# Rotary embedding of q and k as three whole-width GpSimd operations, three projection buffers, and output tiles added by VectorE

## The diff under test

A rotation of q or k was two pairs of half-width products with an addition or subtraction behind each (six operations of 256 elements per partition). It becomes three operations of 512 elements: the whole copy times the cosine into `roped`, the copy times a signed sine in place, and `roped` plus the copy with its halves swapped. One operation is issued in each unit, in six of six units. `raw` gets three places in place of two, and the copies wait for the rotation three before. `sin` is stored four times as wide, with its sign. The output tiles are added to `res` by VectorE from PSUM, in place of ScalarE's copy to `ob` and GpSimd's addition; GpSimd adds the bias ahead of that, in unit 30, and the store waits for the sixth tile.

```diff
-        raw = m.sb("raw", [T, 2, HEADS, DH])
-        tmp = m.sb("tmp", [T, HEADS, DH // 2])
+        raw = m.sb("raw", [T, 3, HEADS, DH])
...
             def project(n, na, b, par, k, part):                      # ScalarE
                 act.wait_ge(pp_done, n + 1)
                 if part < 2:
-                    if not (isinstance(b, int) and b == 0 and k == 0):
-                        act.wait_ge(roped_ready, 2 * (NT * b + k) - 1 + part)
-                    nc.scalar.activation(raw[:, part].rearrange("p h c -> p (h c)"), pp[0:T, :], ACT.Copy,
+                    if not (isinstance(b, int) and b == 0 and 2 * k + part < 3):
+                        act.wait_ge(roped_ready, 2 * (NT * b + k) + part - 2)
+                    nc.scalar.activation(raw[:, (2 * k + part) % 3].rearrange("p h c -> p (h c)"), pp[0:T, :], ACT.Copy,
                                          scale=-SCALE if part == 0 else 1.0).then_inc(pp_act, 1)
...
-                        nc.scalar.activation(ob[:, x], po[0:T, 0:D], ACT.Copy).then_inc(out_evac, 1)
-                        act.wait_ge(out_evac, NT * (q - 1) + x + 1)
...
+                def add_tile(b, kind, k, at):                         # VectorE
+                    if kind == "v":
+                        return
+                    if k == 0:
+                        dve.wait_ge(res_biased, b + 1)
+                    dve.wait_ge(po_done, at + 1)
+                    nc.vector.tensor_tensor(res[:, k], po[0:T, 0:D], res[:, k], ALU.add).then_inc(out_evac, 1)
+                    dve.wait_ge(out_evac, NT * b + k + 1)
+                    dve.sem_inc(po_free, 1)
...
                     steps.get(2 * u, nothing)()
+                    for kind, x, tiles, at in po_uses(q, u, 0, first):
+                        add_tile(q - 1, kind, x, at)
                     if not first or u >= LAG:
                         lo(u - LAG)
+                    for kind, x, tiles, at in po_uses(q, u, 1, first):
+                        add_tile(q - 1, kind, x, at)
                     steps.get(2 * u + 1, nothing)()
...
-                nc.gpsimd.tensor_tensor(quarters(dst), x1, m0, ALU.mult)
-                nc.gpsimd.tensor_tensor(quarters(tmp[:]), x2, m1, ALU.mult).then_inc(rope_step, 1)
-                pool.wait_ge(rope_step, base + 1)
-                ins = nc.gpsimd.tensor_tensor(dst, dst, tmp[:], op)
-                ins.then_inc(rope_step, 1)
-                pool.wait_ge(rope_step, base + 2)
-                if third:
-                    pool.sem_inc(roped_ready, 1)
+                n, s = 2 * (NT * b + k) + part, (2 * k + part) % 3
+                x, out = raw[:, s], roped[:, par, k, part]
+                if op == 0:
+                    pool.wait_ge(pp_act, raw_count(b, k, part))
+                    c = cos[:, k].unsqueeze(1).to_broadcast([T, 4 * HEADS, DH // 4])
+                    nc.gpsimd.tensor_tensor(out.rearrange("p h (r c) -> p (h r) c", r=4),
+                                            x.rearrange("p h (r c) -> p (h r) c", r=4), c, ALU.mult).then_inc(cos_done, 1)
+                elif op == 1:
+                    pool.wait_ge(cos_done, n + 1)
+                    nc.gpsimd.tensor_tensor(x, x, sin[:, k].unsqueeze(1).to_broadcast([T, HEADS, DH]),
+                                            ALU.mult).then_inc(sin_done, 1)
+                else:
+                    pool.wait_ge(sin_done, n + 1)
+                    swapped = bass.AP(raw, s * HEADS * DH + DH // 2, [[3 * HEADS * DH, T], [DH, HEADS], [-(DH // 2), 2], [1, DH // 2]])
+                    halves_of = out.rearrange("p h (r c) -> p h r c", r=2)
+                    nc.gpsimd.tensor_tensor(halves_of, halves_of, swapped, ALU.add).then_inc(roped_ready, 1)
...
-                nc.gpsimd.tensor_tensor(res[:], res[:], ob[:], ALU.add).then_inc(res_step, 1)
...
-                    if u == 10 and not first:
-                        finish(q - 1)
+                    if u == 30:
+                        add_bias(q)
                     if more:
                         k, off = (u - 5) // 6, (u - 5) % 6
-                        if 0 <= k < NT and off < 4:
-                            rope(q + 1, 1 - par, k, off // 2, off % 2)
+                        if 0 <= k < NT:
+                            rope(q + 1, 1 - par, k, off // 3, off % 3)
```

More of the change, by code:

```diff
@@ L1697, in stage_attn @@
         b_o = m.sb("b_o", [T, D])
-        cos, sin = m.sb("cos", [T, NT, DH // 4]), m.sb("sin", [T, NT, DH // 4])
+        cos, sin = m.sb("cos", [T, NT, DH // 4]), m.sb("sin", [T, NT, DH])
         ident = m.sb("ident", [128, 128])
         xT = m.sb("xT", [D, L])
-        raw = m.sb("raw", [T, 2, HEADS, DH])
-        tmp = m.sb("tmp", [T, HEADS, DH // 2])
+        raw = m.sb("raw", [T, 3, HEADS, DH])
         roped = m.sb("roped", [T, 2, NT, 2, HEADS, DH])
@@ L1712, in stage_attn @@
         gate = m.sb("gate", [T, 2, NT, HEADS])
-        res, ob = m.sb("res", [T, NT, D]), m.sb("ob", [T, NT, D])
+        res = m.sb("res", [T, NT, D])
         sc = [m.ps(f"sc{s}") for s in range(2)]
@@ L1725, in stage_attn @@
         pp_done, pp_free, pp_act = m.sem("pp_done"), m.sem("pp_free"), m.sem("pp_act")
-        roped_ready, rope_step = m.sem("roped_ready"), m.sem("rope_step")
+        roped_ready, cos_done, sin_done = m.sem("roped_ready"), m.sem("cos_done"), m.sem("sin_done")
         gt_ready, ge_ready, gate_step, gate_ready = m.sem("gt_ready"), m.sem("ge_ready"), m.sem("gate_step"), m.sem("gate_ready")
-        res_step, stored = m.sem("res_step"), m.sem("stored")
+        res_biased, stored = m.sem("res_biased"), m.sem("stored")
         N_W = 7
@@ L1836, in store @@
             def store(b):
-                sp.wait_ge(res_step, 2 * b + 2)
+                sp.wait_ge(out_evac, NT * b + NT)
                 sp.dma_start(rows_of(h_out, b), res[:]).then_inc(stored, 16)
@@ L2035, in evac @@
                 def evac(kind, x, tiles, at):
-                    if kind == "v" and NT - 1 not in tiles:
+                    if kind == "o" or NT - 1 not in tiles:
                         return
                     act.wait_ge(po_done, at + 1)
[L2039 to L2045, removed]
-                        nc.scalar.activation(ob[:, x], po[0:T, 0:D], ACT.Copy).then_inc(out_evac, 1)
-                        act.wait_ge(out_evac, NT * (q - 1) + x + 1)
+                    hd, g = x // 2 % HEADS, x % 2
+                    nc.scalar.activation(oT[:, hd, g * H:(g + 1) * H], po[:, 0:H], ACT.Copy).then_inc(pv_done, 1)
+                    act.wait_ge(pv_done, GROUPS * q + x + 1)
                     act.sem_inc(po_free, 1)
@@ L2065, in turn @@
                             for kind, x, tiles, at in po_uses(q + 1, u - UNITS, place, False, True):
[L2066 to L2074, removed]
+                                evac(kind, x + GROUPS, tiles, at)
             turns(turn)(act)
@@ L2149, in turn @@
                     invert(UNITS - 1)
-                    for u in range(UNITS, UNITS + LAG):
-                        lo(u - LAG)
+                    for u in range(UNITS, UNITS + 8):
+                        for place in range(2):
+                            if place == 1 and u < UNITS + LAG:
+                                lo(u - LAG)
+                            for kind, x, tiles, at in po_uses(q + 1, u - UNITS, place, False, True):
+                                add_tile(q, kind, x, at)
             turns(turn)(dve)
@@ L2158, in _ @@
             pool.wait_ge(w_loaded, 16 * N_W)
[L2159 to L2174, removed]
-                    pool.wait_ge(pp_act, raw_count(b, k, part))
-                m0, m1, op, dst = ((c, s, ALU.subtract, out[:, :, 0:DH // 2]), (s, c, ALU.add, out[:, :, DH // 2:]))[third]
-                if third:
-                    pool.wait_ge(rope_step, base)
-                nc.gpsimd.tensor_tensor(quarters(dst), x1, m0, ALU.mult)
-                nc.gpsimd.tensor_tensor(quarters(tmp[:]), x2, m1, ALU.mult).then_inc(rope_step, 1)
-                pool.wait_ge(rope_step, base + 1)
-                ins = nc.gpsimd.tensor_tensor(dst, dst, tmp[:], op)
-                ins.then_inc(rope_step, 1)
-                pool.wait_ge(rope_step, base + 2)
-                if third:
-                    pool.sem_inc(roped_ready, 1)
@@ new lines, in rope @@
+            def rope(b, par, k, part, op):
+                n, s = 2 * (NT * b + k) + part, (2 * k + part) % 3
+                x, out = raw[:, s], roped[:, par, k, part]
+                if op == 0:
+                    pool.wait_ge(pp_act, raw_count(b, k, part))
+                    c = cos[:, k].unsqueeze(1).to_broadcast([T, 4 * HEADS, DH // 4])
[10 more added lines that the diff above has]
+                    nc.gpsimd.tensor_tensor(halves_of, halves_of, swapped, ALU.add).then_inc(roped_ready, 1)
@@ L2195, in _, with add_bias @@
                 for part in range(2):
[L2196 to L2201, removed]
+                    for op in range(3):
+                        rope(0, 0, k, part, op)
```

(18 more changed lines are left out.)

## The program it belongs to

```python
qkv = x @ w_qkv
q, k, v = split heads of qkv
q, k = _apply_rope(q, cos, sin), _apply_rope(k, cos, sin)   # o1 = x1*cos - x2*sin, o2 = x1*sin + x2*cos
attn = softmax(q @ k^T * dh ** -0.5)
out = (attn @ v) * sigmoid(x @ w_gates + b_gates)
h = h + out @ w_out + b_out                                 # h is the residual
```

## Where the time went without the edit

| | |
|---|---|
| time before, median of 3 executions | 4203.0 us (4200.02 to 4204.32) |
| the profiled execution's own time | 4211.87 us |
| its span in the profile | 4210.1 us |
| mean granted TensorE clock, share of full speed | 0.852 |
| busy share of the span: TensorE matmul, VectorE, ScalarE, GpSimd | 72%, 66%, 52%, 71% |
| the same in the stretch 2500 to 3400 us, inside the attention stage | 91%, 71%, 72%, 83% |
| granted TensorE clock in that stretch | 0.99 |

### Profiler output for the unedited kernel

How to read it: one execution, slowest core, us unless ns; L and a number is a source line. 1 busy time by engine, 2 the same in 40 slices (tenths; PEclk the granted TensorE clock), 3 DMA queues, 4 the chain that set the end, 5 groups by cost and what they waited for, 6 DMA issues and landing times. The chain is left out here.

```text
span 4210.1 us, 56777 instructions
## 1 busy us (share of the span) xinstructions
PE 3030.8 (72%) x13196; PEld 2077.0 (49%) x13196; DVE 2770.9 (66%) x5618; ACT 2177.8 (52%) x4411; POOL 2996.6 (71%) x3425
## 2 busy tenths in 40 slices
PE   4288898888898898432804999989988999202880
PEld 2134444444444443232701787777777788202770
DVE  4288888888888888652721777667667777412762
ACT  3355555555555555341501777767767777402650
POOL 5388898888888889665515878878879875465550
PEclk8589998999889999756955999999999999556995
DMA  9354443444444444453631010111111101422763
GB/s 146 100 130 104 104 105 95 102 99 101 106 102 106 101 104 102 115 163 103 222 99 49 23 34 23 27 31 28 27 25 26 34 22 24 143 73 88 230 215 91
DMA packets 287877, 380.95 MB, mean 90 GB/s; under 512 B 30100, under 2 KB 250133, under 8 KB 277541
## 3 DMA queue, kind: packets, MB, share of 16 engines
q1 hardware_dynamic: 237180, 311.98, 29.4%
q10 hardware_dynamic: 32872, 43.67, 3.1%
q0 software_dynamic: 17472, 21.66, 1.7%
HBM read 269.71 MB, written 82.86 MB: 84 GB/s over the span
## 5 line engine op out<-in xcount | busy, mean ns | idle before, releaser
L879 POOL TENSOR_TENSOR mb_dbu<-mb_du,mb_bb 128x375 f32<-128x375 f32 x1024 | 941.9, 941 | 135.2 <-DVE mb_hs L965 64.3
L830 ACT ACTIVATE mb_da<-mb_dt,mb_a_neg 128x375 f32<-128x375 f32 x1024 | 558.1, 568 | 336.8 <-DVE mb_hs L965 295.2
L2220 POOL TENSOR_TENSOR at_pr<-at_pr,at_gs 125x750 f32<-125x750 f32 x384 | 552.3, 1438 | 30.2
L2133 DVE TENSOR_TENSOR at_plo<-at_pt,at_phi 125x375 fp32r<-125x375 f32 x768 | 385.2, 543 | 265.3 <-ACT at_phi L2022 255.0
L720 PE MATMUL mb_py<-mb_hcd,mb_ident 128*128 128x375 f32 x1152 | 533.6, 551 | 27.2 <-DVE mb_hcd L957 27.2
L965 DVE TENSOR_TENSOR_SCAN mb_hs<-mb_da,mb_hs,mb_dbu 128x375 f32<-128x375 f32 x512 | 487.6, 983 | 13.2 <-ACT mb_da L830 6.9
L965 DVE TENSOR_TENSOR_SCAN mb_hs<-mb_da,mb_dbu 128x375 f32<-128x375 f32 x512 | 455.3, 924 | 58.4 <-ACT mb_da L830 26.9
L865 POOL TENSOR_TENSOR mb_hcp<-mb_hs,mb_cc 128x375 f32<-128x375 f32 x448 | 424.7, 948 | 92.2 <-DVE mb_hs L965 84.1
L2022 ACT ACTIVATE at_phi<-at_pt 125x375 fp32r<-125x375 f32 x768 | 331.7, 484 | 134.4 <-PE at_pt L1928 123.7
L2141 DVE TENSOR_REDUCE at_nm<-at_sc 125x1 f32<-125x750 f32 x384 | 356.8, 929 | 62.6 <-PE at_sc L1916 62.5
L957 DVE TENSOR_TENSOR mb_hcd<-mb_hs,mb_cb 128x375 f32<-128x375 f32 x576 | 301.7, 526 | 129.7 <-PE mb_cb L703 127.8
(11 more groups left out here) (242 smaller groups left out, 6270.1 us busy)
## 6 DMA issues: line engine op xcount, KB each, us to landing
mb_bb<-brow SPq DMA_DIRECT2D x128, 750.0 KB, 5.6
f_wb<-wsc SPq DMA_DIRECT2D x62, 1028.0 KB, 5.2
mb_cc<-brow SPq DMA_DIRECT2D x224, 187.5 KB, 3.3
wsc<-f_ws ACTq DMA_DIRECT2D x16, 1024.0 KB, 7.1
at_khh<-at_khh SPq DMA_DIRECT2D x64, 187.5 KB, 2.5
at_kll<-at_kll SPq DMA_DIRECT2D x64, 187.5 KB, 2.9
f_xg<-xs SPq DMA_DIRECT2D x62, 193.5 KB, 5.4
f_wf<-in_f_W ACTq DMA_DIRECT2D x32, 256.0 KB, 5.7
```

What stands on the lines that cost most here:

```text
L830: nc.scalar.activation(da[:, j % DA, 0:H], dt[:, d, c, k * H:(k + 1) * H], ACT.Exp, scale=a_neg[:, d, c, n:n + 1]).then_inc(da_ready, 1)
L879: nc.gpsimd.tensor_tensor(dbu[:, j % 4], du[:, d, c, k * H:(k + 1) * H], bb[:, g % 4, n % BN], ALU.mult).then_inc(dbu_ready, 1)
L2133: nc.vector.tensor_tensor(plo[dst], pt[0:T, g, 0:3 * T].rearrange("p (k t) -> p k t", k=3), phi[dst], ALU.subtract).then_inc(lo_ready, 1)
L2220: nc.gpsimd.tensor_tensor(pr[:, u % 3], pr[:, u % 3], gs[:, c:c + 1].to_broadcast([T, L]), ALU.mult).then_inc(scaled, 1)
```

## On the chip

The kernel now needs 1.6% less time.

The changed kernel takes 4135.85 us (median of 4 executions, 4132.97 to 4145.85) against 4203.66 us before (median of 4, 4200.02 to 4208.47). The ratio is 0.9842, 95% interval 0.9823 to 0.9862: 67.8 us faster by the medians, 58 to 74 us by the interval.

What follows compares the result with a forecast made beforehand. GpSimd's bunched rotations were taken to hold up ScalarE and TensorE, and GpSimd might still bind after. Savings of 84 us in seven turns, 6 ahead and 2 at the end sum to 92 us: 4111 us, between 4060 and 4160.

Steps and rivals of the forecast that it cites:

- GpSimd as the bound of a block: Attention turns: a block of six units takes GpSimd 19.4 us where it took 21 to 22, and GpSimd may bind there.
- 12 us a turn: Turns of the attention stage: removing TensorE's waits behind copies and scaled probabilities saves 12 us a turn, 84 us in seven.
- 23 us of stalls in a projecting turn: Projecting turn 161 us, last turn 113 us; missing projections explain perhaps 25 us, so about 23 us are stalls.
- The third place: Copies to raw: with three places a copy needs a rotation finished units earlier, so ScalarE's 74.9 us wait should vanish.
- Moving the output tiles: Output tiles added by VectorE: changes little, since both engines have slack.
- The ends: Outside the turns: rotations ahead of the first turn shrink by about 6 us, the end by about 2.
- the operation of 512 elements: GpSimd's rotation: one operation of 512 elements should take about 1.28 us, between 736 ns for 256 and 1840 for 768.
- the way to a slower kernel: Whole-width operations over 1.6 us, GpSimd's unit over 3.5, scaled probabilities always late: about 4230 us; slower given 0.06.

## Review

### Why the prediction was right, and where its sizes were off

The forecast was 4111 us, 92 us less than before, between 4060 and 4160; measured were 4135.85 us, 68 us less. The direction and the range held. GpSimd was named as what the other engines wait for, and that was right; what its time was worth, and which wait held it, was in part wrong.

**The main cause.** The kernel got 68 us faster because GpSimd needs less time for the rotations, its waits for its own results included. In a turn that projects it makes 36 operations of 1.28 us in place of 72 of 0.73 us, 46.1 us in place of 52.7. The half-width operations also waited for one another: in 880 us with 266 scalings, five and a half turns, the trace before has 24.5 us of idle time ahead of the scaling and 10.2 us ahead of the joining operations, ended by GpSimd's own results, some 6 us a turn; after the change there is none. With VectorE's additions alone the kernel took 4200.0 us; with whole-width operations on top of them, but only two places and the old bunching, it took 4139.5 us, ratio 0.9850, which is the whole gain within the intervals. The dose was tried too: with 0.7 us more GpSimd work per rotation the changed kernel took 4172.4 us. GpSimd was then as busy in the fourth turn as before the change (130.3 against 131.4 us), without the waits among the rotation's operations, and half of the gain stayed. So the shorter work carries about half; that the vanished waits carry the other half is what the traces suggest, but those waits were not run apart.

**GpSimd as the bound of a block.** The prediction said that a block of six units takes GpSimd 21 to 22 us, that it would take 19.4 us, and that GpSimd may bind there. Both figures were too high: the durations that it was worked out from add up to 18.5 us of operations in a block before (six scalings of 1.63 us, twelve operations of 0.73) and 17.5 us after (six of 1.28). GpSimd did bind, before the change and not after it: a block took 19.7 us in the middle of a turn (59.2 us for three) and takes 18.1 us now (54.15 for three). The new length is set by the other engines, since without the rotations' product with the sine, 5 us less work for GpSimd, three blocks took 54.18 us. Here is GpSimd before the change, in the fourth turn, with the copy that waited for it (start, duration, engine, line; in brackets the idle time ahead and what ended it):

```profile
2844.14 1.44 POOL L2220 TENSOR_TENSOR at_pr<-at_pr,at_gs 125x750 f32<-125x750 f32 x1
2845.53 0.74 POOL L2180 TENSOR_TENSOR at_roped<-at_raw,at_sin 125x256 f32<-125x256 f32 x1
2846.23 0.73 POOL L2181 TENSOR_TENSOR at_tmp<-at_raw,at_cos 125x256 f32<-125x256 f32 x1
2847.03 0.74 POOL L2183 TENSOR_TENSOR at_roped<-at_roped,at_tmp 125x256 f32<-125x256 f32 x1
...
2847.91 0.60 ACT L1997 ACTIVATE at_raw<-at_pp 125x512 f32<-125x512 f32 x1 [3.42 <-POOLq L2187]
...
2848.01 0.19 POOL L2218 TENSOR_TENSOR at_gs<-at_ri,at_gate 125x1 f32<-125x1 f32 x1 [0.24 <-POOL at_roped L2183]
2848.28 1.44 POOL L2220 TENSOR_TENSOR at_pr<-at_pr,at_gs 125x750 f32<-125x750 f32 x1
```

ScalarE stands for 3.42 us, but GpSimd never waits for anyone but itself while it does. In all of that turn it waits for VectorE 17.6 us in the first eleven units and 3.7 us in the last seven, and not once over 0.2 us in the thirty between, where the rotations are. That is the mark of the engine that sets the time.

**12 us a turn expected, 8.3 measured.** This is the term that was too large: 84 us in seven turns, where the traces show 58. It was taken from TensorE's waits (11.7 us a turn behind the copies and the probabilities) and from six blocks a turn, two us each. The waits did go away, but part of the time came back as new ones: TensorE waits 12.7 us behind VectorE at the projections in 840 us, 2.3 us a turn, which it hardly did before. And only part of a turn gains (means of the second to the seventh turn): units 11 to 34 took 7.9 us less, the first eleven units 0.2 us more, units 35 to 40 0.8 us more, and the last seven 1.4 us less. The rotations now reach into units 39 and 40; whether that is why was not tried. That the size came this near owes something to luck: GpSimd was relieved of some 13 us a turn (6.6 us of work and 6.3 us of waits), close to the 12 us that were taken from the waits of another engine, and the other engines let 8.3 us of it through.

**23 us of stalls in a projecting turn.** The prediction took a projecting turn for 161 us, the last one, which projects nothing, for 113 us and the missing projections for 25 us of TensorE's work; the remaining 23 us it called stalls. This premise was wrong, though the sum doesn't use it. The 113 us were counted from an output tile that lies seven units inside the last turn; from its first unit to its last, 47 units, that turn lasted 127.2 us, so some 130 us for 48, and by the same sum 6 us are left as stalls. After the change the second to the seventh turn are still 27 us longer than the last one (152.5 against 125.8 us for 48 units), and 26 us with the product with the sine left out. So this much is put down to the projections, not to GpSimd.

**The third place.** The prediction said that with three places the wait for one vanishes, and gave that wait a share in the gain. It vanished and was worth nothing: VectorE's additions with a third place took 4202.2 us, without it 4200.0 us; in 840 us of these traces ScalarE's wait of 62.8 us for a place was gone, and TensorE's wait for scaled probabilities grew from 32.1 to 50.5 us in return. The even spread of the half-width operations brought it to 4174 us, 28 us of the 68, and GpSimd's waits for its own rotations fell by about half with it (6.3 to 3.4 us in the fourth turn); with whole-width operations neither the place nor the spread shows a gain outside the intervals.

**Moving the output tiles.** Expected to change little, and alone it changed nothing: ratio 1.0011 (0.9999 to 1.0024). It is two effects that cancel, 4.8 us less in the last turn and 0.8 us more in each of the seven others. The 4 us that the last turn gives in the changed kernel are of this kind, and the forecast had no term for them. What these additions are worth together with whole-width operations was not run apart. They also free memory: the tile `ob` that they remove is larger than the third place.

**The ends.** 6 us were expected ahead of the first turn and 2 us behind the last; 2 and none came. Ahead of the first turn the projections set the time, not the rotations: the stretch takes 69.2 us after the change, 69.2 us with the product with the sine left out, and 69.2 us with half-width operations spread as well, so the 2 us don't come from the width. The trace after, 2236 to 2270 us (length, busy us of PE, PEld, DVE, ACT, POOL with instruction counts, granted clock, DMA share, GB/s):

```profile
2236.00:2270.00 34.00, 22.82 (x23) 5.43 (x22) 2.33 (x4) 7.16 (x12) 28.18 (x23) 0.50 0.00 1
```

The granted clock is 0.50, TensorE's 1.2 GHz. One projection takes 2.07 us in the timeline there, with ScalarE's copy of 0.60 us behind each, all through one PSUM tile, and GpSimd waits 1.24 us for such a copy.

**What was right:** the operation of 512 elements (1.28 us expected, 1277 to 1284 ns measured) and with it that the way to a slower kernel, operations over 1.6 us, did not come; the direction; and that GpSimd binds in the blocks that project, though before the change and not after it.

### What to carry to other kernels

When several engines wait for one, look at that engine's own idle time in the stretch before pricing the waits of the others, and count its waits for its own results as its work. Here a wait that another buffer removed came back one step further on, since the slow engine had the same work. Once that engine has slack, further cuts were worth nothing, so the gain is the distance to the next bound (here 17.9 to 18.4 us for a block of six units) and not the sum of the waits. An engine that is a little over the pace falls behind slowly, and part of the price shows late in the turn, at a wait for something else (here some 3 us at unit 42, for a rotation).

### What the runs showed of the hardware that was not expected

GpSimd's cost for an addition or product of two tensors is nearly a straight line in these traces: 0.73 us for 256 elements a partition, 1.28 for 512, 1.82 to 1.84 for 768, so by an estimate through these points 2.15 ns an element and 0.18 us fixed. The in-place product, the broadcast cosine and the swapped halves with a negative stride cost the same (1282, 1277 and 1284 ns). The Trainium skill's page GPSIMD Engine Reference, section 3.1, gives 4497 ns for a `tensor_tensor` addition of 2048 float32 elements. The line extended to that size gives an estimate of 4.58 us, 2% more; no run here has that size.

A GpSimd instruction that waits for the semaphore of the one ahead of it stood idle here for 0.08 us ahead of the joining operations (10.2 us for 130 of them), and for 0.14 to 0.24 us at a scaling behind a rotation (24.5 us for 118, two of them longer, up to 0.46 us). 0.24 us is a third of a half-width operation.
